# Seven places in place of four for the half tiles of x at the start of a transformer layer

**Trace summary.** The page is one execution under the profiler, slowest core; times in us unless marked ns, Lnnn a source line. Parts: engine busy times, 40 slices in busy tenths (PEclk is TensorE's granted clock), DMA queues, the critical chain, the costliest instruction groups (busy, mean ns, idle before and its releaser), DMA issues.

```text
span 4851.1 us, 59774 instructions; the slowest of 8 cores (4811.5 to 4851.1 us)
## 1 busy us (share of the span) xinstructions
PE 4756.6 (98%) x23572; PEld 2239.7 (46%) x23572; DVE 2278.7 (47%) x2563; ACT 749.8 (15%) x773; POOL 0.2 (0%) x4
## 2 busy tenths in 40 slices
PE   5999999999999999999999999999998999999999
PEld 3555555444344444444444444444443444444444
DVE  6467675222644444444444444444443333333433
ACT  6566665333100000000000000000000000000000
POOL 0000000000000000000000000000000000000000
PEclk8899999999999999999999999999999999999999
DMA  8323334776644444445455454444447565555554
GB/s 271 116 98 112 105 108 156 226 225 216 222 161 155 159 158 155 161 155 170 163 170 166 165 169 164 162 154 160 154 154 242 180 198 182 186 193 174 196 186 142
DMA packets 171473, 823.13 MB, mean 170 GB/s; under 512 B 18624, under 2 KB 49344, under 8 KB 86976
## 3 DMA queue, kind: packets, MB, share of 16 engines
q1 hardware_dynamic: 142832, 760.02, 47.9%
q10 hardware_dynamic: 28368, 59.30, 3.5%
HBM read 776.78 MB, written 42.47 MB: 169 GB/s over the span
## 4 chain that ended last, share of the span: by engine, by line
PE 95%; DMA 3%; DVE 1%; SPq 1%; ACT 1%; issue 0%; DVEq 0%; ACTq 0%
PE ps L685 49%; PE ps L742 22%; PE ps L521 9%; PE ps L531 9%; PE ps L606 2%; PE ps L577 1%; DMA ring<-xs 1%; PE ps L475 1%; PE ps L571 1%; SPq L410 1%; DMA ringi<-dq 1%; DMA out<-rev 0%; ACT wb L820 0%; DMA ringi<-uq 0%; PE ps L616 0%
## 5 line engine op out<-in xcount | busy, mean ns | idle before, releaser
L685 PE MATMUL ps<-xl,deq 128*128 128x512 bf16 x10816 | 2338.0, 379 | 1.9 <-DVE xl L1243 1.6
L685 PEld LDWEIGHTS ps<-xl,deq 128*128 128x128 bf16 x10816 | 1058.9, 98 | 1282.1 <-issue 8.3
L1189 DVE SCALAR_TENSOR_TENSOR deq<-ringi,gusb 128x1024 bf16<-128x1024 int32 x676 | 828.0, 1225 | 1202.0 <-PE ps L685 1189.3
L742 PE MATMUL ps<-hbuf,deq 128*128 128x512 bf16 x5440 | 1179.3, 380 | 17.0 <-DVE deq L1189 16.9
L742 PEld LDWEIGHTS ps<-hbuf,deq 128*128 128x128 bf16 x5440 | 532.3, 98 | 663.8 <-issue 26.4
L521 PE MATMUL ps<-xln,wb 128*128 128x512 bf16 x2048 | 571.3, 388 | 0.0
L1189 DVE SCALAR_TENSOR_TENSOR deq<-ringi,ds 128x1024 bf16<-128x1024 int32 x256 | 309.3, 1224 | 417.0 <-PE ps L742 383.5
L531 PE MATMUL ps<-attt,wb 128*128 128x512 bf16 x2048 | 446.2, 380 | 0.8 <-ACT attt L877 0.8
L935 ACT ACTIVATE silu<-silu 128x1024 f32<-128x1024 f32 x86 | 91.0, 1059 | 2237.2 <-DVE silu L1280 2237.2
L531 PEld LDWEIGHTS ps<-attt,wb 128*128 128x128 bf16 x2048 | 200.3, 98 | 241.3 <-issue 3.3
L870 ACT ACTIVATE sgm<-ps,km 128x512 bf16<-128x512 f32 x384 | 263.7, 688 | 215.8 <-PE ps L571 167.0
(11 more groups left out here) (91 smaller groups left out, 1292.7 us busy)
## 6 DMA issues: line engine op xcount, KB each, us to landing
ringi<-gq SPq DMA_DIRECT2D x172, 1024.0 KB, 5.6
ringi<-uq SPq DMA_DIRECT2D x172, 1024.0 KB, 5.6
ringi<-dq SPq DMA_DIRECT2D x160, 1024.0 KB, 5.5
ring<-wq SPq DMA_DIRECT2D x64, 1024.0 KB, 5.0
ring<-wo SPq DMA_DIRECT2D x64, 1024.0 KB, 8.4
ring<-xs SPq DMA_DIRECT2D x24, 1024.0 KB, 8.2
xtr<-xt SPq DMA_DIRECT2D x32, 512.0 KB, 4.8
rev<-r2d ACTq DMA_DIRECT2D x60, 256.0 KB, 3.9
```

Of the source, the lines that this page charges most:

```text
L685: return pe.matmul(bank(ic_bank(ic, mat, t)), deq_slot(d)[:, 128 * jj:128 * (jj + 1)], xl2[:, TOK * j + 512 * t:TOK * j + 512 * (t + 1)], ...
L742: ins = pe.matmul(bank(4 * (b % 2) + 2 * jj + t), deq_slot(d)[:, 256 * i + 128 * jj: 256 * i + 128 * (jj + 1)], hbuf[:, TOK * ic + 512 * t ...
L1189: dve.scalar_tensor_tensor(deq_slot(d)[:, 0:width], slot_i(n)[:, col:col + width], -8.0, scale, op0=ALU.add, op1=ALU.mult).then_inc(v_dq, 1)
```

**Old kernel.**

| what | value |
|---|---|
| time, median of 3 runs | 5088.7 us (4849.83 to 5273.98) |
| time of the profiled execution | 4852.63 us |
| span in the profile, slowest core | 4851.1 us (cores 4811.5 to 4851.1) |
| TensorE busy in matmuls | 4756.6 us, 98% |
| VectorE busy | 2278.7 us, 47% |
| ScalarE busy | 749.8 us, 15% |
| DMA, mean over the span | 170 GB/s |
| chain that ended last | PE 95%, DMA 3% (`ring<-xs` 1%) |

**Task.**

```python
x = L0_attn_x                                   # (1, 8192, 4096) float32
x = x + attn(layernorm(x), Wq, Wk, Wv, Wo)      # 32 query heads, one K and V head, rope,
                                                # sigmoid scores over sliding windows of 512
x = x + ffn(layernorm(x), gate_q, gate_s, up_q, up_s, down_q, down_s)

def ffn(x, ...):
    Wg, Wu, Wd = dequant(...)                   # 4-bit values in int32, a scale per 128 rows
    return (silu(x @ Wg) * (x @ Wu)) @ Wd       # 4096 -> 11008 -> 4096
```

**Modification.** The half tiles of x get seven places: the four of the ring and three more spaces, `xp4` in the space of `deq`, `xp5` in that of `sgm`, `xp6` in that of `attt`, all three used by their other owners only later. Each place has a semaphore of its own (`ld_x`). The weights that follow still use the ring of four; a load into a ring place waits for the last half tile of x that had it.

```diff
 NSLOT = 4
+NX = 7
...
+    xp4 = at("xp4", 2048, F32, 208896)
+    xp5 = at("xp5", 2048, F32, A2 + 30784)
+    xp6 = at("xp6", 2048, F32, A1 + 23552)
...
+    def x_place(n):
+        k = n % NX
+        if k < NSLOT:
+            return ring[:, 2048 * k:2048 * (k + 1)]
+        return (xp4, xp5, xp6)[k - NSLOT][:, :]
...
         def ld_val(n):
-            return 16 * (n // NSLOT + 1)
+            return 16 * ((n - L_WQ) // NSLOT + 1)
...
             if n < L_WQ:
-                return a_x, n + 1
+
+                return a_x, max(m for m in range(L_WQ)
+                                if m % NX == n % NSLOT) + 1
...
             def free_slot(n):
-                if n >= NSLOT:
-                    sp.wait_ge(*slot_used(n - NSLOT))
+                sp.wait_ge(*slot_used(n - NSLOT))
...
-            def load_tile(n, tile):
-                for hf in range(2):
-                    load_f(n + hf, xs[128 * tile:128 * (tile + 1),
-                                      2048 * hf:2048 * (hf + 1)])
+            def load_tile(i):
+                tile = TILE_ORDER[i]
+                for n in (2 * i, 2 * i + 1):
+                    if n >= NX:
+                        sp.wait_ge(a_x, n - NX + 1)
+                    sp.dma_start(x_place(n),
+                                 xs[128 * tile:128 * (tile + 1),
+                                    2048 * (n % 2):2048 * (n % 2 + 1)]
+                                 ).then_inc(ld_x[n % NX], 16)
...
-                    act.activation(wb[:, c:c + 2048], slot_f(n + hf),
+                    act.activation(wb[:, c:c + 2048], x_place(n + hf),
...
-                    dve.wait_ge(ld[(n + hf) % NSLOT], ld_val(n + hf))
+                    dve.wait_ge(ld_x[(n + hf) % NX], 16 * ((n + hf) // NX + 1))
...
-                            slot_f(n + hf)[:, 512 * k:512 * (k + 1)])
+                            x_place(n + hf)[:, 512 * k:512 * (k + 1)])
```

More of the change, by code:

```diff
@@ L208, in sem @@
             return top.enter_context(nc.semaphore(name))
+        ld_x = [sem(f"ld_x{i}") for i in range(NX)]
         ld = [sem(f"ld{i}") for i in range(NSLOT)]
@@ L314, in sp_program @@
             for i in range(12):
-                load_tile(2 * i, TILE_ORDER[i])
+                load_tile(i)
                 if i == 3:
```

**Predicted.** The prediction took transfers of x to bound the kernel for most of the time until 97.9 us, then TensorE, 98% busy. 2.4 MB more at 310 GB/s saves 8 us: 4850 less 8, about 4842 us, range 4815 to 5090 us.

**Effect.** The kernel needs nearly the same time, 0.39% less.

Seven places are faster by 0.39%: the ratio of the times is 0.9961, with a 95% interval of 0.9946 to 0.9977, which is 19 us of 4849 us.

What follows compares the result with a forecast made beforehand.

Steps and rivals of the forecast that it cites:

- Where the change can act: First 145 us, x tiles loaded, normalised, transposed: any gain must come before 97.9 us and is kept to the end.
- The volume that the dry DMA engines could have moved: Loads of x, 20 to 100 us: 2.4 MB more if 310 GB/s were held throughout, worth 8 us.
- The sum is 4850 less 8 us: Whole kernel: only the DMA gain is subtracted, nothing is added, giving about 4842 us.
- The rival, that seven transfers in flight make the first tiles land later: First x tiles: shared DMA engines delay every transposition, about 10 us more, 4860 us; no separate chance given.

**Why the prediction was right in its direction and put the gain at less than half.**

**The main cause.** The change gained 19 us (0.39%) where 8 us were forecast, by two parts. The first is the one that was meant: the loads of x no longer wait for places, the DMA engines stay busy, and the stage in which x is loaded, normalised and transposed ends some 6 us earlier at a like clock. The second, and larger, is that a stretch of some 162 us at a granted TensorE clock of 0.81, which makes a core some 20 to 26 us longer, came on some core in all seven compared runs of before and in six of eleven after. (A run counts as one with the stretch where its slowest core took over 4830 us.) What the stretch alone is worth was shown without touching the loads: with four places kept and TensorE's waits during this stage filled with matmuls whose result nobody uses, the stretch came in two of seven runs, against 35 of 36 runs of the kernel before over all comparisons, the stage was no shorter, and the ratio was 0.9961, just that of the change. Why more places make it rarer is not shown.

**Where the change can act: right for the loads, wrong for the rest.** The prediction held that everything must come before TensorE's unbroken run of matmuls (97.9 us before) and is then kept, since TensorE is busy for 98% of the span. After, that run began at 93.5 us on the slowest core, at 89.6 to 92.6 us on those without the stretch. What was won there was kept: core 1 of before took 4814.7 - 139.0 = 4675.7 us from its first query matmul, with which the stage ends, to its end, core 4 of after 4808.1 - 133.4 = 4674.7 us, and the means over all cores without the stretch agree as well, 4677 us in both. But the stretch lay from some 108 to 269 us on the slowest core of before, behind the start of that run, so not all that the change brought came ahead of it.

**The volume that the dry DMA engines could have moved: right in size.** The prediction took 2.4 MB, 8 us at 310 GB/s, as the loss by waiting for places between 20 and 100 us. After, 2.8 MB more were moved in that time on the slowest core. On cores without the stretch the first query matmul came 6 us earlier and the span was 6.4 us shorter. Between runs that had the stretch the time fell by 9.1 us, from 4849.4 to 4840.3 us; that this is more than 6 us may be because more cores of a run of before have the stretch and the slowest of them counts. With five places in place of seven, the first query matmul came 4.4 us earlier than before and the runs without the stretch took 4817.7 us, against 4819.6 us with seven, so most of the part comes with the first place more.

**"The sum is 4850 less 8 us": the step that failed.** It took TensorE's clock for the same before and after, and left out a term. In the five runs without the stretch the time was 4819.6 us, 20.6 us below the six with it; 5/11 of 20.6 us are 9.4 us, and 9.1 and 9.4 us make the 18.5 us between the means of before and after. Of the 9.1 us the stage accounts for some 6, so the term that was left out is worth some 9 to 12 us. That there was such a time could be seen beforehand: the cores of the profile before lay in pairs at 4811 to 4824 and at 4839 to 4851 us, and on the longer ones the clock was 0.81 from some 108 to 269 us. The prediction did not use the clock. That the change would make the stretch rarer could not be read from that profile.

**The rival, that seven transfers in flight make the first tiles land later: it did not happen to an extent that counts.** The first statistics began at 8.3 us on the slowest core of after and at 7.2 us on that of before; the transposes of the second tile began at 26.7 against 26.3 us and those of the third at 33.9 against 35.8 us.

**What brings the stretch.** In the profiles of before and after it began on both cores of a pair, some 5 us after the clock had risen from 0.5 to 1 behind an idle time of TensorE and with the matmuls for keys running; but on other cores the clock rose in the same way and no stretch followed. Filling the idle times made it rare, with seven places too: neither of two runs had it, and they took 4814.6 us in the mean, 0.71% below before. With four places and only the wait ahead of the ninth tile filled, both of two runs had it, on four of their eight pairs of cores, so that wait is not the only one that counts; on one pair the clock went from 0.5 straight to 0.81 and stayed there for some 270 us. DMA traffic does not bring it each time: with seven places and four more copies of 1 MB beside TensorE's run, two of eight runs were still without it. Holding back TensorE's run with seven places, so that on one core it idled for 8.8 us ahead of it, gave back nearly the whole gain (ratio 0.9990), and five of six runs had the stretch.

The Trainium skill, in "TensorE: Matmul & The Clock Gate", section "Part 1: The HAM clock gate", tells of a peak-current limit that takes a die to 13/16 of the clock once a third core of it runs dense matmuls, and holds it while the load lasts. The value agrees, 0.81. The rest does not: in the profiles of before and after two cores of a die had it while the other two ran at 1.00, and it ended after some 162 us though TensorE went on at 98% busy.

**Left open.** Why seven places make the stretch rarer while TensorE still idles ahead of the same matmuls is not settled. The waits are shorter (3.4 in place of 5.4 us ahead of the ninth tile on the slowest cores), and lengthening that wait went the expected way, but with too few runs. How often the stretch comes also differs between chips: on one of two chips it came on 40 of 80 pairs of cores of the kernel before, on the other on 33 of 36. Whether the coincidence of the cores of a pair or of a die decides it was not tried.

**What to carry to other kernels.**

Before summing the gain of a stage, compare the spans and the granted clocks of all cores: where the slowest core is slow by its clock, the sum needs a term for how often that will be so after. A load queue that waits for places costs only what the DMA engines could have moved while they stood still; here the first place more was worth most of it. Where TensorE idles for short times ahead of dense matmuls, matmuls whose result nobody uses, put into those waits, are worth a run by themselves: here they gave 0.39% alone and, in two runs, 0.71% with the earlier loads.

**What the runs showed of the hardware that was not expected.**

A stretch of some 162 us at 0.81 of the full clock, on pairs of cores, behind a rise of the clock from 0.5 to 1 in dense matmuls; on one pair in one run it followed on 0.5 directly and lasted some 270 us. It cost 20.6 us between the two levels of the kernel after. By the pairs of cores in the compared runs whose longer core took over 4830 us, it came on 8 of 44 pairs after, on 73 of 116 in the 29 runs of before that were made beside the experiments, and on 2 of 28 with four places and filled waits. Matmuls of an identity with a tile of ones, whose result nobody uses, were enough to keep the clock up through most of the waits: behind the first filled wait the transposes took 1.05 us for 16, against 3.88 us for 32 before. The granted clock that a profile shows can be wrong early in the span: one core of before was given 1.00 from 20 to 60 us while its transposes took the 3.85 us for 32 that they take at 0.5.
